# One turn of a token router reordered: which product TensorE makes first, and when VectorE adds x

## What was changed

In each turn TensorE makes the pixel factors (`p_sf`) ahead of the logits, and from turn 3 on it centres the next pair and transposes x ahead of the count sums. From turn 3 on the count sums are put into psD (after the rows have been read from it) instead of psM. VectorE adds x right after the mixing, and only then numbers slots (`place_rows`), then sums squares for the next pair. Turns 1 and 2 keep the order of the numbering and of the count sums.

```diff
--- before.py
+++ after.py
@@ -206,8 +206,8 @@
         p_freq = psT[0:4 * S, 0:2 * P]
         p_sf = psT[:, 2 * P:2 * P + C]
         p_log = psM[:, 0:P]
-        p_base = psM[:, P:P + 2 * E]
-        p_sum = psM[:, P + 2 * E:P + 3 * E]
+        p_early = psM[:, P:P + 3 * E]
+        p_late = psD[:, 512:512 + 3 * E]
 
 
         centre_in = sem("centre_in")
@@ -804,6 +804,7 @@
                     st = Steps(SET_STEPS + FIRST_STEPS + TURN_STEPS * (T.i - 1) - (0 if T.front else 1))
                 i = T.i
                 u = T.back.u if T.back else None
+                first = isinstance(i, int) and i in (1, 2)
 
                 def normalise():
                     newton_step(st, i, 0)
@@ -902,6 +903,7 @@
 
                 def place_rows():
 
+                    p_base, p_sum = (p_early if first else p_late)[:, 0:2 * E], (p_early if first else p_late)[:, 2 * E:]
                     dve.wait_ge(base_mm, i)
                     st.wait(st.done(nc.vector.tensor_tensor(
                         start[:], p_base.rearrange("p (h e) -> p h e", h=2),
@@ -918,7 +920,6 @@
                     nc.vector.scalar_tensor_tensor(slots[u][:], slot_f[:], float(E * CAP - 1), over[:], ALU.add,
                                                    ALU.add).then_inc(slots_done, 1)
 
-                first = isinstance(i, int) and i in (1, 2)
                 if T.front:
                     normalise()
                 if T.back:
@@ -933,10 +934,10 @@
                     place_rows()
                 if T.front:
                     mix_in()
+                if T.front:
+                    add_x()
                 if T.back and not first:
                     place_rows()
-                if T.front:
-                    add_x()
                 if T.ahead:
                     square_next()
                 assert st.n == (FIRST_STEPS if not T.back else LAST_STEPS if not T.front else
@@ -1068,8 +1069,13 @@
                 i = T.i
                 opening = isinstance(i, int) and i == 0
 
+                first = isinstance(i, int) and i in (1, 2)
+
                 def sum_counts():
+                    p_base, p_sum = (p_early if first else p_late)[:, 0:2 * E], (p_early if first else p_late)[:, 2 * E:]
                     pe.wait_ge(run_done, i)
+                    if not first:
+                        pe.wait_ge(rows_done, i)
                     counts = run[:].rearrange("p h e t -> p (h e) t")[:, :, TT - 1]
                     nc.tensor.matmul(p_base[:, 0:E], before_b[:], counts[:, 0:E], start=True, stop=True)
                     nc.tensor.matmul(p_base[:, E:], before_b[:], counts[:, E:], start=True, stop=False)
@@ -1083,6 +1089,13 @@
                     wait_past(pe, x1T_done, 2 * i)
                     nc.tensor.matmul(p_freq, mean_q[:].rearrange("p q s -> p (q s)"), dft_rows,
                                      start=True, stop=True).then_inc(freq_mm, 1)
+                if T.front:
+
+                    pe.wait_ge(freq_done, i + 1)
+                    for a in range(2):
+                        last = nc.tensor.matmul(p_sf, row_freq[:, a * P:(a + 1) * P], dft_cols[:, a, :],
+                                                start=(a == 0), stop=(a == 1))
+                    last.then_inc(sf_mm, 1)
                 if T.back:
 
                     pe.wait_ge(x1T_done, 2 * i)
@@ -1090,13 +1103,6 @@
                         last = nc.tensor.matmul(p_log[:, t * 2 * E:(t + 1) * 2 * E], x1T[:, t * P:(t + 1) * P], cgw[:],
                                                 start=True, stop=True)
                     last.then_inc(logits_mm, 1)
-                if T.front:
-
-                    pe.wait_ge(freq_done, i + 1)
-                    for a in range(2):
-                        last = nc.tensor.matmul(p_sf, row_freq[:, a * P:(a + 1) * P], dft_cols[:, a, :],
-                                                start=(a == 0), stop=(a == 1))
-                    last.then_inc(sf_mm, 1)
                 if opening:
 
                     pe.wait_ge(diag_done, 1)
@@ -1110,7 +1116,7 @@
                         last = nc.tensor.matmul(psX[:, at.start * C:at.stop * C], ones[0:C, :],
                                                 cf_diag[:, at, :].rearrange("k b c -> k (b c)"), start=True, stop=True)
                     last.then_inc(cf_mm, 1)
-                if T.back:
+                if first:
                     sum_counts()
                 if T.ahead:
                     for half in range(2):
@@ -1121,15 +1127,20 @@
                     last = turn_x(T.front)
                 if T.front:
                     last.then_inc(x_ready, 1)
+                if T.back and not first:
+                    sum_counts()
+                if T.front:
 
                     pe.wait_ge(x1_done, i + 1)
-                    wait_past(pe, base_read, i)
+                    if first:
+                        pe.wait_ge(base_read, i)
                     for t in range(TT):
                         last = nc.tensor.transpose((psT, psM)[2 * t // TT][:, t % (TT // 2) * P:(t % (TT // 2) + 1) * P],
                                                    x1[:, 2 * t:2 * t + 2, :].rearrange("p s c -> p (s c)"), ident)
                     last.then_inc(x1_turned, 1)
 
                     wait_past(pe, rows_done, i)
+                    wait_past(pe, base_read, i)
                     for half in range(2):
                         pe.wait_ge(x1T_done, 2 * i + half + 1)
                         for t in range(half * TT // 2, (half + 1) * TT // 2):
```

## What the kernel has to compute

```python
x = x + _L0_conv_ref(_ln_c(x), W, b)       # xn * cf + xn * sf
...
sf = jnp.fft.fft2(x.mean(axis=1, keepdims=True), axes=(-2, -1)).real.mean(axis=1)
...
t = _to_tokens(x)
logits = _ln_t(t) @ gate_w + gate_b
idx = jnp.argmax(softmax(logits), axis=-1)
pos = (jnp.cumsum(one_hot, axis=0) * one_hot).sum(-1) - 1
kept = pos < C
buf = zeros((E, C, D)).at[idx, where(kept, pos, C)].set(_ln_t(t), mode='drop')
ybuf = relu(buf @ w1 + b1) @ w2 + b2
t = t + ybuf[idx, minimum(pos, C - 1)] * (prb * kept)
```

## Where the time went without the edit

| | |
|---|---|
| median of 3 runs | 488.95 us (482.07 to 495.52) |
| the profiled execution's own time, and its span | 483.55 us, 481.8 us |
| busy in the span: PE, DVE, ACT, POOL | 269.0, 248.5, 152.7, 227.7 us |
| busy from 125 to 154 us (one turn): PE, DVE, ACT, POOL | 14.74, 17.25, 8.72, 15.71 us |
| granted TensorE clock from 125 to 154 us, share of full speed | 0.60 |

### One profiled run, no edit

The page is one execution under the profiler, slowest core; times in us unless marked ns, Lnnn a source line. Parts: engine busy times, 40 slices in busy tenths (PEclk is TensorE's granted clock), DMA queues, the critical chain, the costliest instruction groups (busy, mean ns, idle before and its releaser), DMA issues.

```text
span 481.8 us, 5284 instructions
## 1 busy us (share of the span) xinstructions
PE 269.0 (56%) x1503; PEld 188.4 (39%) x1503; DVE 248.5 (52%) x691; ACT 152.7 (32%) x275; POOL 227.7 (47%) x235
## 2 busy tenths in 40 slices
PE   7697365374545647160028796736296282658462
PEld 5575354363434536160004453413153141324251
DVE  5787392664828476635002594625176052347843
ACT  3464224141331614030004674415163051335200
POOL 0106647166372746657673522574517554742300
PEclk9576566655666666555559998966788576959967
DMA  6991202003000000000018030313022030100089
GB/s 227 412 415 55 69 11 71 9 19 97 5 15 4 14 11 12 13 12 14 12 24 159 19 81 23 73 41 71 22 66 47 25 71 16 41 12 8 10 322 375
DMA packets 39096, 36.16 MB, mean 75 GB/s; under 512 B 29035, under 2 KB 31660, under 8 KB 39074
## 3 DMA queue, kind: packets, MB, share of 16 engines
q1 hardware_dynamic: 29474, 25.71, 17.6%
q0 software_dynamic: 7264, 5.87, 4.4%
q10 hardware_dynamic: 2336, 4.33, 2.3%
HBM read 16.23 MB, written 21.36 MB: 78 GB/s over the span
## 4 chain that ended last, share of the span: by engine, by line
DVE 22%; another core or an unknown queue 22%; PE 17%; issue 15%; ACT 12%; POOL 6%; DMA 5%; SPq 1%; ACTq 0%; POOLq 0%; DVEq 0%
PE psD L1208 8%; ACT hid L654 7%; POOL slot_rows L487 6%; DVE squares L766 3%; PE psX L1195 3%; DMA x_flat<-token_out 2%; DVE mix L884 2%; DVE mix L889 2%; PE psC L1195 2%; DVE rows L863 2%; DVE xn L817 1%; DMA pix<-in_x_dram 1%; DVE x L895 1%; ACT yT L664 1%
## 5 line engine op out<-in xcount | busy, mean ns | idle before, releaser
L487 POOL DMA_INDIRECT slot_rows<-rows,slots x128 | 127.2, 994 | 105.5 <-DVE slots L918 67.2
L523 POOL DMA_INDIRECT token_out<-ys,meta x94 | 93.5, 994 | 102.9 <-DVE ys L997 77.6
L977 DVE TENSOR_TENSOR with_b<-psD,b_all 128x256 f32<-128x256 f32 x40 | 17.0, 424 | 95.6 <-remote 68.6
L1208 PE MATMUL psD<-hid,w_in 128*64 128x256 f32 x320 | 50.5, 443 | 9.9 <-ACT hid L654 8.3
L664 ACT COPY yT<-psD 128x256 f32<-128x256 f32 x40 | 15.0, 374 | 112.1 <-remote 75.7
L1218 PE MATMUL psD<-kc,yT 128*128 128x128 f32 x80 | 17.9, 309 | 57.4 <-ACT yT L664 53.6
L1218 PEld LDWEIGHTS psD<-kc,yT 128*128 128x128 f32 x80 | 9.9, 152 | 61.6 <-ACT yT L664 56.5
L766 DVE TENSOR_REDUCE squares<-sq 128x16 f32<-128x1024 f32 x16 | 19.4, 1215 | 26.7 <-issue 24.9
L1208 PEld LDWEIGHTS psD<-hid,w_in 128*64 128x64 f32 x320 | 21.7, 152 | 27.9 <-ACT hid L654 15.0
L1136 PE MATMUL psD<-kc,x1T 128*128 128x128 f32 x128 | 28.3, 410 | 7.3 <-ACT x1T L600 6.4
L1074 PE MATMUL psM<-run,before_b 128*128 128x8 bf16 x8 | 1.5, 192 | 53.0 <-DVE run L856 53.0
(11 more groups left out here) (175 smaller groups left out, 527.6 us busy)
## 6 DMA issues: line engine op xcount, KB each, us to landing
slot_rows<-empty_row SPq DMA_DIRECT2D x8, 660.0 KB, 8.8
slot_in<-slot_rows SPq DMA_DIRECT2D x7, 660.0 KB
x_in<-in_x_dram SPq DMA_DIRECT2D x8, 512.0 KB
token_out<-zero_row SPq DMA_DIRECT2D x8, 512.0 KB, 12.1
slot_rows<-rows,slots POOLq DMA_INDIRECT x128
w_in<-in_L_ffn_w_dram SPq DMA_DIRECT2D x24, 64.0 KB
token_out<-ys,meta POOLq DMA_INDIRECT x94
x_in<-token_out SPq DMA_DIRECT2D x2, 512.0 KB, 4.0
```

What stands on the lines that cost most here:

```text
L487: pool.indirect_dma_start(out=slot_rows, out_offset=bass.IndirectOffsetOnAxis(ap=slots[G.u][:, s:s + 1], axis=0), in_=rows[G.u][:, s, :], ...
L523: pool.indirect_dma_start(out=token_out, out_offset=bass.IndirectOffsetOnAxis(ap=ids[:, UT * b + i, 1:2], axis=0), in_=ys[b][:, i, :], in_ ...
L977: nc.vector.tensor_tensor(with_b2[:], psD[:, 512 * w + 2 * P:512 * w + 2 * P + UT * C].rearrange("p (i c) -> p i c", c=C), b2_all[:, bass. ...
L1208: last = nc.tensor.matmul(psD[a * C:(a + 1) * C, 512 * w:512 * w + 2 * P], w2_in[u][:, half, :], hid[w][:, half, a, :], start=(half == 0), ...
```

## Measured

The kernel now needs 0.77% more time.

The change made the kernel slightly slower: a median of 487.26 us over 42 runs (480.71 to 491.78) against 485.15 us for the kernel before, measured again in 42 runs. The ratio is 1.0077, with a 95% interval from 1.0045 to 1.0109. Executions of one kernel fall into a faster and a slower state, and each ratio here is taken from the faster ones of both kernels, so that it is not quite the quotient of the medians. About 6 us of gain had been forecast.

The account below looks back on a forecast made before the run. No engine fills a turn of about 28 us; a chain between engines bounds it. Weighing gains of 0 to 3 us against 10 to 25 us gave about 6 us: 483 us, between 466 and 494.

Parts of the forecast that it names:

- the long wait before the logits: VectorE's idle time before reading the logits, on the chain of a turn: 5.90 us in the turn shown.
- The second reading: Before the logits' read: the spectrum holds the logits' signal back, so 2 to 5 us more a turn, 10 to 25 us.
- The first reading: Before the logits' read: the 5.90 us run from the logits' start, leaving 0 to 0.5 us a turn, 0 to 3 us.
- A third reading: Spectrum's product owns the delay, now ahead of the logits: 2 us a turn more, near 500 us; slower by over 2%: 0.12.
- its chain of a turn: Add x1, turn, centre, square, root, read logits, choose experts, fill rows, mix, next x1; a turn of about 28 us.
- the wait for the pixel factors: VectorE's idle time before the pixel factors, 5.4 us over three turns; should vanish, 1.8 us at the mean of three.
- ScalarE's root: Before turning x1, ScalarE's root needs squares behind numbering; so about 1.6 us of numbering and pixel-factor wait together reach the chain.
- The 1.81 us of numbering: On VectorE, numbering (124.40 to 126.21) now comes behind the addition, bringing x1 forward, but the squares still stand behind it.
- Six equal turns: The gain if the 5.90 us run from the logits' start: 0 to 0.5 us a turn, 0 to 3 us in six.

## Looking back

### Why the prediction was wrong

**The main cause of the outcome.** Putting the spectrum's products (the pixel factors) ahead of the logits on TensorE delays the logits, on which VectorE waits in every turn. With only that put back the changed kernel took 482.82 us, 0.9972 of the kernel before, where the whole change stood at 1.0077; with only that done to the kernel before it took 492.86 us, 1.0261. The delay is larger than the spectrum's own 0.66 us, because the logits' signal comes late while GpSimd sends rows. In turn 1, ahead of the first send, the same order left the read where it was (29.98 us against 30.04); in turn 2, beside the sends, it came 2.1 us later. With 8 sends for 16 in the kernel before, VectorE's idle time before the logits in turn 5 fell from 5.90 to 1.15 us and the turn from 28.55 to 22.3 us.

**The step that failed: what the long wait before the logits is.** The prediction left two readings open. Either the 5.90 us ran from the logits' start, so that a start 1 to 1.5 us later would eat nearly all the gain, or the spectrum behind the logits held their signal back, so that 2 to 5 us a turn would come off. The second reading earned the forecast its 6 us, and it fell in turn 2, where the spectrum's place is all that changed (the kernel before, then the kernel after):

```profile
47.95 3.60 PE L1090 MATMUL psM<-cgw,x1T 128*128 128x16 f32 x16
...
58.22 0.39 DVE L828 TENSOR_TENSOR lg<-psM,rstd 128x128 f32<-128x128 f32 x1 [7.66 <-remote]
```

```profile
48.42 0.66 PE L1096 MATMUL psT<-dft_cols,row_freq 64*128 64x64 f32 x4 [0.46 <-issue]
49.01 1.96 PE L1103 MATMUL psM<-cgw,x1T 128*128 128x16 f32 x16
...
60.32 0.39 DVE L829 TENSOR_TENSOR lg<-psM,rstd 128x128 f32<-128x128 f32 x1 [9.81 <-remote]
```

With the spectrum ahead the logits were read later, not sooner. The first reading had the right direction but not the size: the logits started 1.06 us later, as forecast, and were even recorded as done 0.58 us sooner (50.97 against 51.55), yet they were read 2.1 us later. With the spectrum first alone the waits for the logits from 95 to 215 us rose from 16.8 to 30.4 us. A third reading, that the unexplained delay belongs to the spectrum's product itself, fell too: that product's signal came at 49.09 us in this turn, 0.01 us after its recorded end. The evidence for the second reading was the last turn, which has no spectrum and waited only 0.85 us. A missing spectrum is not what made that wait short, since the kernels with the spectrum ahead wait longer in the other turns; what did is open. The sums also differ in their turns: 0 to 3 us was made of six turns, 10 to 25 us of five.

**What was overlooked: GpSimd's sends run beside the wait.** The prediction looked for the cause on TensorE alone, and its chain of a turn left the sends out. In the kernel before, the sends of turn 4's slots begin at 127.06 us and take 20.2 us; the logits were recorded as done at 136.82 us and read at 143.43. A record's end that lies 6.6 us ahead of the read, with VectorE idle, says that the end can't be taken for the signal. The Trainium skill says so too: in "Perfetto Trace Analysis", section "Tensor Engine Instruction (MATMUL, LD_WEIGHTS)", a product's end is an estimate from its size, and the signal goes out when PSUM has acknowledged the writes. The traces agree that the two can lie apart: the read came 6.6 us behind the end in this turn, and 0.1 us behind it in the same turn with half of the sends. Not every product beside the sends is late. ScalarE squared the centred x1 0.04 us after the product's recorded end (130.18 + 3.78):

```profile
130.18 3.78 PE L1136 MATMUL psD<-kc,x1T 128*128 128x128 f32 x16 [0.73 <-ACT x1T L600]
...
134.00 1.02 ACT L607 ACTIVATE sq<-psD 128x1024 f32<-128x1024 f32 x1 [1.30 <-PE psD L1136]
```

The sends also close a loop. VectorE needs products of TensorE before it can number slots, and the next sends wait for the slots. In turns 4 to 7 of the kernel before, and 5 to 7 of the one after, the last of these reads that had to wait began only when the sends of the pair before were through. In turn 5 of the kernel before it is the pixel factors, and after the change the transposed x (the last send and the read that waits, before and then after):

```profile
146.36 0.98 POOL L487 DMA_INDIRECT slot_rows<-rows,slots  x1 [0.30 <-issue]
...
149.73 0.23 DVE L876 TENSOR_TENSOR sf_all<-psT,kc 128x64 f32<-128x64 f32 x1 [1.33 <-remote]
```

```profile
149.79 0.98 POOL L487 DMA_INDIRECT slot_rows<-rows,slots  x1 [0.30 <-issue]
...
153.16 1.22 DVE L896 TENSOR_TENSOR x<-mix,psX 128x1024 f32<-128x1024 f32 x1 [2.04 <-remote]
```

Both reads start 2.4 us after the last send is through. So the change moved that wait to another product more than it removed it: from first send to first send, this turn went from 28.52 to 26.55 us and the next one from 26.37 to 26.62.

**The part that was right: the wait for the pixel factors vanishes.** From 95 to 215 us it was 5.4 us in three turns and is nil after. Adding x also moved forward: from the read of the logits to the addition it is 8.19 us in turn 4 after (118.42 to 126.61) and was 11.33 us before (114.88 to 126.21). And ScalarE's root does hold back the turning of x1, as was said: the first copy of turned x1 starts 4.58 us behind the addition where it was 3.33. From the read of the logits to that copy 1.89 us came off (12.77 against 14.66), where 1.6 us had been forecast.

**The numbering's place was undervalued.** The 1.81 us of numbering were booked as nearly lost to that root. With numbering put back ahead of the addition, and all else as in the changed kernel, it took 502.04 us, 1.0316, and its waits for the logits from 95 to 215 us were 33.7 us against 18.0. In turn 4 its logits ended 13.1 us behind the first send and were read 2.6 us after the last one was through; in the changed kernel they ended 9.2 us behind the first and were read 5.1 us before the last was through. Numbering later makes the sends begin later, so that more of the next logits' way lies ahead of them. This gain is what keeps the change at 1.0077. It was not seen with short sends: with 8 for 16 the change still cost 7.4 us (445.36 against 437.95), and there the later numbering made the way from the logits' read to the slots 1.31 us longer.

**Turns were counted alike that are not.** Six equal turns were summed, but turns 1 and 2 keep VectorE's old order: there the change has only its costly half. Turn 2 is 2.09 us late at its slots. Turn 3 adds 2.84 us: 1.52 us by its logits (read at 91.26 us against 87.64), and 1.31 us from their read to the slots (10.96 against 9.65), as the numbering stands behind x there for the first time. Turns 4 to 7 win back 3.5 us. In the last turn 4.17 us are gained at the slots, and GpSimd, still busy with the rows of turn 7, starts them no sooner; its queue ends 1.36 us later than before.

**Still open.** Why sends hold back TensorE's signals is not settled, nor why some of them and not others. TensorE having more work behind the product doesn't bring the signal forward: 8 products added behind the logits left the ratio at 1.0222 where it was 1.0261. Whether it is the sends' issue on GpSimd, their DMA traffic or their signals was not told apart. Nor does the distance from the first send settle it: logits that end 9.8 us behind it were read 6.6 us later in turn 5 of the kernel before, those that end 11.3 us behind it 2.1 us later in turn 6 of the changed one, and in the last turn of the kernel before, 10.1 us behind it and with sends running, 1.2 us later.

### What to carry to other kernels

Where an engine waits for a product well past the product's recorded end, look at what the other engines and queues do in that stretch before moving work about on the engine that makes it; halving the suspect's work is a cheap test. Give the first place on an engine to the product whose reader stands idle, even if the other one is small: here the wait for the pixel factors was 5.4 us in three turns, that for the logits 16.8 us in four. And count separately the turns that a change exempts, and those whose gain ends in a queue that is still busy.

### What the runs showed of the hardware

That TensorE's signals come late beside indirect sends by GpSimd was not expected: in turn 5 the logits were read 6.6 us after their recorded end with 16 sends running, and 0.1 us after it with 8 sends that were already through. Products as small as the count sums are held as well: the trace has their signal at 121.26 us in turn 4 of the kernel before, 3.0 us after their recorded end at 118.22 us and 2.6 us after the last send was through, and 0.01 us after it (99.515, signal at 99.528) in the same turn with half of the sends. Other products beside the sends are not held: the centred x1 of turn 5 was used 0.04 us after its recorded end, 6.9 us behind the first send.
